# A token tower on one core: the last table store moves to ScalarE's queue, and TensorE's fillers, GpSimd's roots and the bias work are put in another order

**Profile.** One profiled execution on the slowest core, in us unless ns is written; L12 is line 12 of the kernel. 1 busy time (PEld: TensorE's weight loads), 2 busy tenths in 40 slices (PEclk: granted clock), 3 DMA queues, 4 the chain that ended last, 5 costly groups with the idle time before them and its releaser, 6 DMA issues.

```text
span 81.0 us, 2139 instructions
## 1 busy us (share of the span) xinstructions
PE 71.0 (88%) x706; PEld 60.8 (75%) x708; DVE 46.0 (57%) x163; ACT 36.2 (45%) x104; POOL 53.6 (66%) x90
## 2 busy tenths in 40 slices
PE   4999998687994889999999999999999999999400
PEld 1395376355761469989999999999999999999300
DVE  1149977959898797727455869973799300000000
ACT  3886903331528915735565558666212021120300
POOL 7697735930588836677877877869822867768620
PEclk9999999999999999999999999999999999999997
DMA  1886999999610000112007000012110433565553
GB/s 24 182 238 207 327 403 473 414 404 439 258 60 0 0 2 4 47 51 72 8 6 198 0 0 13 1 33 65 34 47 7 153 125 111 191 173 183 205 162 129
DMA packets 5730, 11.05 MB, mean 136 GB/s; under 512 B 1464, under 2 KB 3964, under 8 KB 5336
## 3 DMA queue, kind: packets, MB, share of 16 engines
q1 hardware_dynamic: 3770, 8.39, 28.8%
q0 software_dynamic: 1008, 1.14, 5.6%
q10 hardware_dynamic: 942, 1.38, 4.9%
HBM read 8.07 MB, written 2.84 MB: 135 GB/s over the span
## 4 chain that ended last, share of the span: by engine, by line
PE 51%; DVE 15%; POOL 13%; issue 7%; DMA 4%; ACT 2%; POOLq 2%; DVEq 0%
PE ps L839 15%; POOL attention L528 13%; PE ps L848 13%; PE ps L674 6%; PE ps L811 5%; PE ps L710 5%; DMA table_rows<-acc 4%; PE ps L683 4%; DVE sort_pick L1100 2%; DVE stats L951 2%; POOLq L103 2%; DVE wide_rows L1007 1%; DVE x L959 1%; DVE zmax L981 1%; DVE attention L982 1%
## 5 line engine op out<-in xcount | busy, mean ns | idle before, releaser
L528 POOL DMA_INDIRECT attention<-table_rows,tok_place x12 | 11.9, 989 | 6.4 <-issue 3.4
L627 ACT ACTIVATE act_hid<-ps,w_now 128x128 f32<-128x128 f32 x44 | 12.5, 368 | 7.5 <-PE ps L839 7.5
L511 POOL DMA_INDIRECT tok_place<-row_places,tok x12 | 11.9, 992 | 3.7 <-issue 3.7
L848 PE MATMUL ps<-w_sb,act_hid 128*128 (+1 forms) x104 | 13.6, 275 | 0.0
L848 PEld LDWEIGHTS ps<-w_sb,act_hid 128*128 128x128 f32 x104 | 12.6, 192 | 0.0
L839 PE MATMUL ps<-xT,w_now 128*128 x88 | 11.9, 278 | 0.1
L839 PEld LDWEIGHTS ps<-xT,w_now 128*128 128x128 f32 x88 | 10.7, 192 | 0.4 <-issue 0.3
L674 PE MATMUL ps<-zeros 128*128 128x512 bf16 x26 | 9.8, 486 | 1.2 <-DVE zeros L934 1.2
L873 PE MATMUL ps<-acc,pick 128*128 128x128 bf16 x100 | 10.6, 220 | 0.0
L873 PE MATMUL ps<-tab_rest,pick 128*128 128x128 bf16 x100 | 10.4, 218 | 0.0
L873 PE MATMUL ps<-tab_low,pick 128*128 128x128 bf16 x100 | 10.2, 218 | 0.0
(11 more groups left out here) (165 smaller groups left out, 136.1 us busy)
## 6 DMA issues: line engine op xcount, KB each, us to landing
w_sb<-w SPq DMA_DIRECT2D x1, 2064.0 KB, 12.9
w_sb<-w SPq DMA_DIRECT2D x1, 2048.0 KB, 17.4
mm_in<-x_mm SPq DMA_DIRECT2D x1, 1280.0 KB, 8.5
out<-attention ACTq DMA_DIRECT2D x4, 256.0 KB
b_sb<-b SPq DMA_DIRECT2D x1, 512.0 KB, 18.2
out<-attention SPq DMA_DIRECT2D x2, 256.0 KB
acc<-rows_by_expert SPq DMA_DIRECT2D x1, 390.0 KB, 3.4
table_rows<-acc SPq DMA_DIRECT2D x5, 64.0 KB
```

Of the source, the lines that this page charges most:

```text
L511: pool.indirect_dma_start(out=tok_place[:, j:j + 1], out_offset=None, in_=row_places.ap()[:, :], in_offset=bass.IndirectOffsetOnAxis(ap=to ...
L528: pool.indirect_dma_start(out=got[:, j, :], out_offset=None, in_=table_rows.ap()[:, :], in_offset=bass.IndirectOffsetOnAxis(ap=tok_place[: ...
L627: act.activation(act_hid[:, b % 2, c, :], ps_hid[b % 2][:, c, :], ACT.Gelu, bias=w1_step[b][:, F + c:F + c + 1]).then_inc(gelu_done, 1)
L848: mm = pe.matmul(ps_y[b % 2], act_hid[:, b % 2, c, :], w2_sb[:, one(b, experts[b]), c, :], start=(c == 0), stop=(c == FC - 1))
```

**Starting point.**

| what | value |
|---|---|
| median of 3 runs | 83.1 us (82.73 to 83.41) |
| the profiled execution's own time | 82.94 us |
| its span in the trace | 81.0 us |
| mean granted TensorE clock | 0.993 |
| busy: TensorE, VectorE, ScalarE, GpSimd | 71.0, 46.0, 36.2, 53.6 us |
| chain that ended last: TensorE, VectorE, GpSimd, DMA | 51%, 15%, 13%, 4% |

**Task.**

```python
h = EMBED(x)                                      # 668 numbers, width 128
xn = layernorm(h)
q, k, v = split(xn @ W_qkv + b_qkv)               # 8 heads of 16
a = softmax((q - k) * 0.25, over the 16 of a head) * v
h = h + xn + a @ W_proj + b_proj
x2 = layernorm(h)
probs = softmax(x2 @ Ws + bs)                     # 8 experts
e = argmax(probs)
out = h + max(probs) * (gelu(x2 @ W1[e] + b1[e]) @ W2[e] + b2[e])
```

**Change tried.** The store of the sixth table tile is issued by ScalarE in place of SyncE. The fillers read a constant of ones that the program's preamble sets, without a wait for `zeros`; ahead of the phases there are 5 in place of 6, behind them 3 in place of 4, and the two single fillers between the pairs become 0 and 2. The bias preparation is split in two parts; the second part, the weight difference and `center` stand later in GpSimd's stream, among the roots, and `center` leaves VectorE. VectorE rounds the third pair's phases before the first statistics. The gate weights and their copy come after the last scores and the last share.

```diff
         phase_cols = ph_in[:, (TILES - 1) * P:]
+        filler = nc.const_aps.tensor(1.0, [P, F], BF16)
...
-                n = P if t < TILES - 1 else LAST_OUT
+            for t in range(TILES - 1):
                 sp.wait_ge(tab_done, t + 1)
-                sp.dma_start(table_rows.ap()[t * P:t * P + n, :], acc[0:n, t, 0:D]).then_inc(table_out, 16)
+                sp.dma_start(table_rows.ap()[t * P:t * P + P, :], acc[:, t, 0:D]).then_inc(table_out, 16)
...
-            pool.tensor_tensor(rest[:, :], row, bias_high, ALU.subtract).then_inc(bias_rest, 1)
-            pool.wait_ge(bias_rest, 1)
-            pool.tensor_tensor(bias3[2 * QUARTER:, :], rest[2 * QUARTER:, :], bias_mid[2 * QUARTER:, :],
-                               ALU.subtract).then_inc(bias_low, 1)
-            pool.wait_ge(bias_low, 1)
-            pool.wait_ge(w_in, 16)
-            pool.tensor_tensor(w[:, D:2 * D], w[:, 0:D], w[:, D:2 * D], ALU.subtract).then_inc(wz_done, 1)
-            pool.wait_ge(wz_done, 1)
+            def bias_parts(i):
+
+                at = (slice(0, 2 * D), slice(2 * D, 3 * D + E))[i]
+                pool.tensor_tensor(rest[:, at], row[:, at], bias_high[:, at], ALU.subtract).then_inc(bias_rest, 1)
+                pool.wait_ge(bias_rest, i + 1)
+                pool.tensor_tensor(bias3[2 * QUARTER:, at], rest[2 * QUARTER:, at], bias_mid[2 * QUARTER:, at],
+                                   ALU.subtract).then_inc(bias_low, 1)
+                pool.wait_ge(bias_low, i + 1)
+
+            bias_parts(0)
...
             pair_root(PAIR_ORDER[0], mv, rstd)
+            pool.wait_ge(w_in, 16)
+            pool.tensor_tensor(w[:, D:2 * D], w[:, 0:D], w[:, D:2 * D], ALU.subtract).then_inc(wz_done, 1)
+            pool.wait_ge(wz_done, 1)
             pair_root(PAIR_ORDER[1], mv, rstd)
             inverse_root(HALF, slice(TILES, TILES + 1), mv, rstd)
+            bias_parts(1)
+            pool.wait_ge(con_in, 16)
+            pool.tensor_scalar(center[:, :], ident, -1 / D, 0.0, ALU.add, ALU.add).then_inc(center_done, 1)
+            pool.wait_ge(center_done, 1)
             pair_root(PAIR_ORDER[2], mv, rstd)
...
             sines(0)
-
-            act.wait_ge(bias_row, 1)
-            act.activation(bias3[0:QUARTER, :], bias_high[0:QUARTER, :], ACT.Copy).then_inc(bias_copied, 1)
             sines(1)
-            act.wait_ge(bias_rest, 1)
-            act.activation(bias3[QUARTER:2 * QUARTER, :], bias_mid[QUARTER:2 * QUARTER, :], ACT.Copy
-                           ).then_inc(bias_copied, 1)
+            high_copy(ZV)
+            mid_copy(0, ZV)
             sines(2)
             act.activation(scratch[:, 2:3], zeros[0:1, 0:1], ACT.Exp)
 
             def x1T_copy(i, g):
+                if i == 2:
+                    mid_copy(1, LATER)
                 act.wait_ge(x1T_ps, i + 1)
...
-            for step, i in ((x1T_copy, 0), (x1T_copy, 1), (exps, 0), (exps, 1), (x1T_copy, 2), (attT_copy, 0), (exps, 2),
+            x1T_copy(0, PAIR_ORDER[0])
+            high_copy(LATER)
+            for step, i in ((x1T_copy, 1), (exps, 0), (exps, 1), (x1T_copy, 2), (attT_copy, 0), (exps, 2),
...
+                act.dma_start(table_rows.ap()[t * P:t * P + LAST_OUT, :], acc[0:LAST_OUT, t, 0:D]).then_inc(table_out, 16)
...
-                    pe.matmul(ps_idle, zeros[:, 0:P], zeros[:, 0:F], start=True, stop=True)
-
-            pe.wait_ge(zeros_set, 1)
-            keep_warm(6)
+                    pe.matmul(ps_idle, filler[:, 0:P], filler, start=True, stop=True)
+
+            keep_warm(5)
...
-            keep_warm(4)
+            keep_warm(3)
...
             def idle(i, g):
-                keep_warm(1)
+                keep_warm((0, 2)[i])
 
             def gate_weights(i, g):
 
 
+                pe.wait_ge(bias_copied, 4)
+                pe.wait_ge(bias_low, 2)
                 pe.matmul(ps_gate_wb[:, 1, :], ones_bf[0:BIAS_ROWS, :], b_gate, start=True, stop=True)
                 pe.wait_ge(w_in, 16)
                 pe.wait_ge(center_done, 1)
                 pe.matmul(ps_gate_wb[:, 0, :], center[:, :], w_gate, start=True, stop=True).then_inc(gate_ready, 1)
 
-            for step, i in ((x1_turn, 0), (idle, 0), (scores, 0), (x1_turn, 1), (scores, 1), (gate_weights, 0),
-                            (idle, 1), (x1_turn, 2), (scores, 2), (att_turn, 0), (project, 0), (att_turn, 1),
+            for step, i in ((x1_turn, 0), (idle, 0), (scores, 0), (x1_turn, 1), (scores, 1), (idle, 1),
+                            (x1_turn, 2), (scores, 2), (gate_weights, 0), (att_turn, 0), (project, 0), (att_turn, 1),
...
+            def whole(i):
+
+                g = PAIR_ORDER[i]
+                a, b, c = SINE_TILES[g]
+                dve.wait_ge(phases_done, i + 1)
+                dve.tensor_scalar(turns[:, a:b, c:], ps_phase[g][:, a - 2 * g:, c:D], ROUND, ROUND, ALU.add, ALU.subtract
+                                  ).then_inc(turns_done, 1)
+
             def fraction(i):
 
                 g = PAIR_ORDER[i]
                 a, b, c = SINE_TILES[g]
                 phase = ps_phase[g][:, a - 2 * g:, c:D]
-                dve.wait_ge(phases_done, i + 1)
-                then(dve.tensor_scalar(turns[:, a:b, c:], phase, ROUND, ROUND, ALU.add, ALU.subtract))
+                dve.wait_ge(turns_done, i + 1)
                 dve.tensor_tensor(frac[:, a:b, c:], phase, turns[:, a:b, c:], ALU.subtract).then_inc(frac_done, 1)
...
+            whole(0)
             fraction(0)
+            whole(1)
             fraction(1)
+            whole(2)
             dve.wait_ge(sines_done, 1)
...
+            norm1(1, PAIR_ORDER[1])
             dve.wait_ge(h_added, 1)
             dve.tensor_tensor(h_beta[0:n, :], h[0:n, t, :], vel_gb[0:n, 1, :], ALU.add).then_inc(beta_added, 1)
-            norm1(1, PAIR_ORDER[1])
...
-            dve.wait_ge(con_in, 16)
-            dve.tensor_scalar(center[:, :], ident, -1 / D, None, ALU.add).then_inc(center_done, 1)
...
-            for step, i in ((norm1, 2), (shift, 1), (weigh, 0), (share, 0), (weigh, 1), (share, 1), (gate_copy, 0),
-                            (shift, 2), (weigh, 2), (share, 2),
+            for step, i in ((norm1, 2), (shift, 1), (weigh, 0), (share, 0), (weigh, 1), (share, 1),
+                            (shift, 2), (weigh, 2), (share, 2), (gate_copy, 0),
```

More of the change, by code:

```diff
@@ L270, in build @@
         bias_low = sem("bias_low")
+        turns_done = sem("turns_done")
         h_added = sem("h_added")
@@ L373, in _ @@
             sp.dma_start(acc[:, :, :], rows_by_expert.rearrange("(t p) n -> p t n", p=P)).then_inc(acc_in, 16)
-            for t in range(TILES):
-                n = P if t < TILES - 1 else LAST_OUT
+            for t in range(TILES - 1):
                 sp.wait_ge(tab_done, t + 1)
-                sp.dma_start(table_rows.ap()[t * P:t * P + n, :], acc[0:n, t, 0:D]).then_inc(table_out, 16)
+                sp.dma_start(table_rows.ap()[t * P:t * P + P, :], acc[:, t, 0:D]).then_inc(table_out, 16)
             for c, (a, b) in enumerate(DMA_PARTS):
@@ L552, in sines, with high_copy, mid_copy @@
                 ins.then_inc(sines_done, 1)
+            ZV, LATER = slice(0, 2 * D), slice(2 * D, 3 * D + E)
+            def high_copy(at):
+                act.wait_ge(bias_row, 1)
+                act.activation(bias3[0:QUARTER, at], bias_high[0:QUARTER, at], ACT.Copy).then_inc(bias_copied, 1)
+            def mid_copy(i, at):
+                act.wait_ge(bias_rest, i + 1)
+                act.activation(bias3[QUARTER:2 * QUARTER, at], bias_mid[QUARTER:2 * QUARTER, at], ACT.Copy
+                               ).then_inc(bias_copied, 1)
             sines(0)
-            act.wait_ge(bias_row, 1)
-            act.activation(bias3[0:QUARTER, :], bias_high[0:QUARTER, :], ACT.Copy).then_inc(bias_copied, 1)
             sines(1)
-            act.wait_ge(bias_rest, 1)
-            act.activation(bias3[QUARTER:2 * QUARTER, :], bias_mid[QUARTER:2 * QUARTER, :], ACT.Copy
-                           ).then_inc(bias_copied, 1)
+            high_copy(ZV)
+            mid_copy(0, ZV)
             sines(2)
```

**Estimate beforehand.** The prediction took the tail to be bound by GpSimd's gathers behind the last table store, and the front by a chain from TensorE to ScalarE and VectorE: 83.1 - 0.9 + 0.3 = 82.5 us, range 81.5 to 83.7.

**After the run.** The edit cost 2.2% of the run time.

The changed kernel takes 84.82 us (median of 4 runs, 84.24 to 85.22); the kernel before took 82.91 us beside it (82.53 to 83.41, 4 runs). The ratio is 1.022, with a 95% interval of 1.0135 to 1.0305: slower, and outside the range of the prediction.

A forecast was written before the change was run, and what follows sets the result against it.

The forecast's parts named there:

- the tail: End stretch, bound by GpSimd's twelve gathers of table rows, the first waiting for the last table store; 0.9 us saved.
- the front: Opening chain from TensorE to ScalarE and VectorE, where work put between two links counts in full; some 0.3 us lost.
- The last store lands late because it stands behind the fifth in one queue: Tail: the 16 KB store lands 3.28 us after issue; on ScalarE's queue it should save some 0.9 us.
- The tail is bound by the gathers: Tail: GpSimd's twelve gathers of table rows set its end, and the first waits for the last table store.
- The earlier phases bring little: Front: phase products start about 0.75 us earlier, but VectorE waits for all phases before its first statistics; little arrives.
- some 0.15 us is left: Front: gain left from up to 0.4 us at the first scores, after delays to the third pair's normalisation.
- The bias copy (0.25 us), the gate weights (0.15) and the gate copy (0.11): Front: between exponentials and the copy behind, ahead of attention turns, and where VectorE does not wait; costs as named.
- A clock that rises two microseconds later: Front: fewer fillers delay TensorE's clock, scores run at half speed, 84.0 us; slower by over 1% had chance 0.15.

**Why the prediction was wrong.**

The forecast was 82.5 us: 0.9 us saved in the tail, 0.3 us lost in the front. The kernel takes 84.82 us against 82.91, 2.2% more. **The main cause is the new order of the work in the front: it costs 1.33 us with TensorE held at 2.4 GHz, and 1.7 us with the old fillers.** With everything of the change but the fillers the kernel took 85.12 us against 83.42, the whole loss. With the fillers alone it took 83.87 against 83.42, with the store alone 82.93 against 83.42, neither clear of the noise. With the old and the new order under the same many fillers, which held TensorE at 2.4 GHz, the new order took 22.63 us from the first phase product to the rank product, the old one 21.30, in one trace each. Two parts of the order carry the loss: with VectorE's rounding of the third pair's phases and three pieces (bias copy, gate weights, gate copy) put back, and all else as changed, the kernel took 83.35 us against 82.91, a ratio of 1.011 (1.001 to 1.021), and its four runs (82.89 to 83.79 us) all lie below the changed kernel's four (84.24 to 85.22).

Point by point:

- *The last store lands late because it stands behind the fifth in one queue, and on ScalarE's queue it saves 0.9 us.* Wrong. On ScalarE's queue it lands after 3.48 us, against 3.28 before, and after 3.08 us where it alone was moved. The Trainium skill says under "DMA: Bandwidth & Descriptors", "Issuing engines are not separate DMA queues", that transfers run on the same 16 engines whichever engine starts them, and that only issue time is saved. The traces agree. The place in the queue is refuted from the other side too: with the fillers alone the store stood behind the fifth in SyncE's queue, and in that trace it landed in 1.5 us.
- *The tail is bound by the gathers, which wait for that store.* Wrong as a price: a second chain ends almost with them. In the trace with the fillers alone the first gather starts 34.34 us behind the rank product, against 36.00 before, and the span still ends 54.38 us behind it, against 54.65. So 1.66 us at the gathers was worth 0.27 us, and the chain that ended last no longer passed through them but through TensorE's lookup products. Its line of the chain (start us, us, what), and the store in its list of DMA issues (KB, us to landing):

```profile
60.94 15.95 PE ps L873 x276
```

```profile
table_rows<-acc SPq DMA_DIRECT2D x1, 16.0 KB, 1.5
```

- *The earlier phases bring little, since the first statistics now wait for all of them; some 0.15 us is left.* The mechanism was right, and the size was not. The wait takes the whole gain and more: the first scores start 0.29 us later than before (10.60 for 10.31), though in the old order the same fillers start them at 9.76 us. With the third rounding put back behind the first statistics the first turns start at 8.65 us in place of 9.38, and the stretch from the first phase product to the rank product is 24.27 us in place of 25.33. The kernel took 83.90 us against 82.91, a ratio of 1.017 for 1.022, with intervals that overlap.
- *The bias copy (0.25 us), the gate weights (0.15) and the gate copy (0.11) stand on the chain.* Right that they do, and too small one by one: between the second exponentials and the third scores the chain grew by 0.47 us, ahead of the third exponentials by 0.18, ahead of the first residual sum by 0.16, 0.81 us for a forecast of 0.51. But 0.45 us of it is given back before the rank product, so this term did not miss by much in the trace. With the three put back where engines wait, the stretch from the first phase product to the rank product is 24.46 us in place of 25.33; the kernel took 83.95 us against 82.91, a ratio of 1.015 for 1.022, again with intervals that overlap.
- *A clock that rises two microseconds later is the way to a slower kernel, at 84.0 us.* It was treated as the unlikely case, and the late rise came: by the pace of TensorE's products it moved from about 11.5 to about 15.9 us, and scores and turns at 1.2 GHz take 1.51 us of the 2.17 us between the two traces. (The forecast put the rise before at 10.9 us.) But this is not the loss of the fillers alone. With the fillers alone the clock also rises late, at a cost of 1.0 us, and the early phases pay 0.55 us of it. With the old fillers in the new order it rose early and was lost again in a wait of 2.01 us for the first normalised rows. Six fillers in place of three behind the phases filled the idle time and gave nothing back (85.12 us against 83.42).

The step that failed most is the front's sum of +0.3 us, where the traces have 2.17 us. It priced each moved piece alone and had nothing in it for a slow level of the clock, which came to 1.51 us, and it counted 0.15 us of gain from the earlier phases and the filler dropped ahead of the first scores, where the wait for all phases made 0.29 us of loss. The second step that failed is the tail's 0.9 us, of which nothing came (0.13 us longer). Open is how much of the late rise in the changed kernel is due to its fillers and how much to its waits, as the rise also moves from one execution to the next: with the store alone moved, under the opening of the kernel before, it came ahead of the first scores (1.10 us for 1.69). Open is also why the 16 KB store takes over 3 us in most traces.

**What to carry to other kernels.**

Where two chains run side by side within a microsecond of each other, price a moved piece on both: the bias copy, the gate weights and the gate copy all came to stand where the engine that does them is on the chain. An instruction that waits for a later result must not be put ahead of one that could start at once on the same engine: the third rounding held the first statistics back, and without it the first turns started 0.73 us earlier. And before a wait on the chain is shortened, look for what ends just behind it: 1.66 us at the gathers moved the end by 0.27 us. A change of several parts is best run part by part, as two of these (the fillers and the store) made no difference that can be told.

**What the runs showed of the hardware.**

What TensorE is given does not alone fix when its clock rises. Two kernels whose TensorE streams open alike, with 20 fillers from 0.76 us on, finished them 1.31 us apart; first the one with the old order of the work behind them, then the one with the new (timeline of TensorE):

```profile
0.76 7.24 PE L675 MATMUL ps<-const-bfloat16-1.0 128*128 128x512 bf16 x20 [0.76 <-PEq L1285]
```

```profile
0.76 5.93 PE L696 MATMUL ps<-const-bfloat16-1.0 128*128 128x512 bf16 x20 [0.76 <-PEq L1316]
```

At 0.43 and 0.22 us a filler that puts the rise at about 6.4 and 3.7 us, where the records of the granted clock begin too. The Trainium skill says under "TensorE: Matmul & The Clock Gate", Part 1, that the activity monitor runs free of the kernel's start and that the point of transition varies for that reason; these two traces agree that it varies, by some 2.7 us. Without the many fillers it came later in all traces but one: in the kernel before TensorE was busy in all of the stretch from 2 to 10 us, and the rise came around 11.5 us. The exception is the new order with the old fillers, where it came during the phases, and the clock fell again in a wait of 2.01 us: the granted clock reads 0.50 from 8.2 to 14.8 us.

The same 16 KB store of the table landed in 3.0 to 3.5 us in eight of the eleven traces, in 2.4 and 2.6 us in two and in 1.5 us in one, on either queue.

The center, 128x128 subtractions of a constant, took 0.20 us on VectorE before and takes 0.67 us on GpSimd.
